# DLRM tower on one core: top-layer pieces spread over the block, twelve of sixteen sums on ScalarE, another chunk order

## The chip, the cores and the metric

One core of one Trainium2 chip runs the whole kernel. The metric is the device time of one execution in microseconds (us), from the runs of the kernel. All arithmetic is in float32.

## The reference

```python
e = jnp.stack([tbl_0[ids[:, 0]], ..., tbl_31[ids[:, 31]]], axis=1)   # 2048 x 32 x 64
idx_i, idx_j = np.triu_indices(32, k=1)                              # 496 pairs
left = jnp.einsum('bpd,pde->bpe', e[:, idx_i, :], W)                 # W: 496 x 64 x 64
z = jnp.sum(left * e[:, idx_j, :], axis=-1)                          # 2048 x 496
h = jnp.concatenate([z, dense_ctx], axis=1)                          # 2048 x 512
h = jnp.maximum(h @ W_top1 + b_top1, 0.0)                            # 512
h = jnp.maximum(h @ W_top2 + b_top2, 0.0)                            # 256
y = h @ W_top3                                                       # 1
```

Every sample looks up 32 fields of 64 numbers. Each of the 496 pairs of fields is combined through a 64x64 matrix of its own. The 496 results and 16 dense numbers go through three dense layers, called the top layer here.

## The kernel before

**Blocks.** The 2048 samples are worked on in five blocks of 128, 384, 512, 512 and 512 (`WIDE`), numbered 0 to 4. Within a block two fields share the 128 partitions, so there are 16 "pairs" of fields; block t, pair n is written t.n here.

**Gathers.** GpSimd (POOL, L451) issues one indirect DMA for each field and each 128 samples: 512 in all, 8 for each pair of a block of 512. Pairs 0 to 3 go to `kept`, the others to a ring of four `raw` buffers. TensorE transposes a pair into the PSUM tile `side` (`turn`, L486) and ScalarE copies it into `x` (`take_x`, L650).

**Steps.** Each block has two kinds of steps. A *near* step is two matmuls into PSUM tile `left` (L508, L509; four small ones at L499 to L505 for pairs inside a group) and one VectorE multiply into `prods` (L757); there are 76 in every block. A *cross* step is two matmuls (L522, L523) with the samples on the partitions, one VectorE multiply into `cprods` (L766), and then 16 sums of 64 columns each: the first `ACT_SEGS` on ScalarE, one ACTIVATE with an accumulator output for each (`sum_cross`, L664), the rest in one VectorE reduce (L781). There are 12 cross steps for each 128 samples, so 48 in a block of 512. `left` is a ring of three, `cprods` a ring of three (`CSLOTS`), `prods` a ring of eight.

**Periods.** After every fourth near step (`BURST`) TensorE adds the products of four earlier near steps over their columns into PSUM tile `z_sum` (`reduce`, L539). The steps from one such place to the next are called a *period* here. A block has 19, numbered 0 to 18: in a block of 512 periods 0 and 1 have no cross step, three have two and the other fourteen have three, beside four near steps. ScalarE copies `z_sum` into `z` after three chunks of sums (`take_z`); the third chunk is made of 28-row pieces between which 4 rows of the dense numbers stand, so its copy is four instructions (L678), and the dense numbers come in by four DMAs (`dense`, L388). A fourth chunk holds sums of cross steps, transposed by TensorE (`fourth`, L549) and copied by ScalarE (`take_fourth`, L685).

**Top layer.** The top layer of block t is cut into *pieces* of four matmuls that run during block t+1 in `side`: layer 1 (L563), layer 2 (L567), and at last layer 3 (L574). For a block of 512 there are 12 pieces of 256 columns and the last one, 13 in all; for blocks 0 and 1, 7 in all. ScalarE takes each result (`take_mlp`, L692, L696, L699). The top layer of block 4 has nothing to run beside: it is the tail (`finish`, L592).

**Order.** All queues follow one order that a planner, `schedule` (L96), writes ahead of time: it counts an estimated time of each engine forward and puts each step, transposition, piece and sum in its place. It allows at most one piece in a period:

```python
            if since == 4 and crossed and todo:
                pieces.setdefault((t, i, 1), []).append(todo.pop(0))
```

`since` counts steps from the last reduce, so a piece stands ahead of the fourth or so step of a period, and all pieces stand in the first periods of a block from period 1 on.

The tail of TensorE runs chunks 0 and 1 of layer 1, the last reduces, the transposes of the fourth chunk, then layer 1 of chunks 2 and 3:

```python
                for r in range(ROUNDS - BURST // 2, ROUNDS):
                    reduce(t, r)
                fourth(t)
                for c in range(2, CHUNKS):
                    for j in range(H1 // P):
                        last = layer1(t, j, c, tail_bank(j))
```

Of the kernel before, what the change touches and what calls it, by code (L numbers as in the profile page):

```python
# [13 lines left out]
P = 128  # L14
BATCH = 2048
F = 32
# [13 lines left out]
KEPT = 4  # L30
KEPT_COLS = KEPT * P
SEGS = 2 * 2 * KEPT
ACT_SEGS = 10
CROSSES = [(PAIRS - KEPT) * s for s in SUBS]
# [44 lines left out]
CHUNK_END = [sum(CHUNK_ROUNDS[:c + 1]) for c in range(SUMMED)]  # L79
CROSS_ROW = 12  # L80
DENSE_ROWS = 28
MLPS = H1 // P + H2 // P + 1
# [13 lines left out]
def schedule():  # L96
# [39 lines left out]
    for t in range(BLOCKS):  # L136
        here = []
        order.append(here)
        near, far, todo = 0, 0, list(PIECES[t - 1]) if t else []
        crossed = t == 0  # L140
        last, since = {}, -9

# [12 lines left out]
        for i in range(STEPS[t]):  # L155
# [11 lines left out]
            sum_up((t, i), CSLOTS)  # L167
            if since == 4 and crossed and todo:
                pieces.setdefault((t, i, 1), []).append(todo.pop(0))
                pe += 3.412 * WIDE[t - 1] / PARTS[t - 1] / BANK + 0.4  # L170
                act = max(act, pe) + 0.2 + WIDE[t - 1] / PARTS[t - 1] / 1200
# [77 lines left out]
def dlrm_kernel(nc, ids, tables, w_pairs, dense_t, w_top1, b_top1, w_top2, b_top2, w_top3,  # L249
                ident_in, sel_in, out):  # L250
    ctx = ExitStack()
    with ctx:
# [78 lines left out]

        def cz_col(t, k):
            n, s = far_of(t, k)
            return s * P + 32 * (n - KEPT) + CROSS_ROW if n < 8 else BANK + s * P + SEGS * (n - 8)

# [41 lines left out]
        def _(sp):  # L377
# [10 lines left out]
            def dense(t):  # L388
                if t >= 1:
                    sp.wait_ge(mlp_out, FIRST_LAYER[t - 1])  # L390
                for g in range(4):
                    p = 32 * g + DENSE_ROWS
                    sp.dma_start(z_chunk(t, 2, slice(p, p + 4)),
                                 dense_t[4 * g:4 * g + 4, FROM[t]:FROM[t] + WIDE[t]]).then_inc(dense_in, 16)

# [61 lines left out]
        def _(pe):  # L457
# [95 lines left out]
            def layer1(t, j, c, bank, h=0):  # L553
                if j == 0 and h == 0:
                    if c == 0 and t == 0:
                        pe.wait_ge(top_in, 16 * 5)
                    if c < SUMMED:
                        pe.wait_ge(z_ready, t * SUMMED + c + 1)
                    else:
                        pe.wait_ge(fourth_ready, t + 1)  # L560
                    if c == 2:
                        pe.wait_ge(dense_in, (t + 1) * 4 * 16)
                return nc.tensor.matmul(bank, w1[:, c * H1 + j * P:c * H1 + (j + 1) * P], part(t, h, z_chunk(t, c)),  # L563
                                        start=(c == 0), stop=(c == CHUNKS - 1))

# [13 lines left out]
            def top(t, o, h):  # L579
                side_free()  # L580
                bank = side[:, 0:WIDE[t] // PARTS[t]]
                if o == H1 // P and h == 0:
                    pe.wait_ge(mlp_taken, FIRST_LAYER[t])
                if o == MLPS - 1:
                    pe.wait_ge(mlp_taken, TOPS[t + 1] - 1)
                    last = layer3(t)
                else:
                    for c in range(H1 // P):
                        last = layer1(t, o, c, bank, h) if o < H1 // P else layer2(t, o - H1 // P, c, bank, h)
                last.then_inc(mlp_out, 1)  # L590

            def finish(t):  # L592
                for j in range(H1 // P):
                    if j % 2 == 0:
                        pe.wait_ge(prods_ready, START[-1] - 2 + j // 2)
                    for c in range(2):
                        layer1(t, j, c, tail_bank(j))
                for r in range(ROUNDS - BURST // 2, ROUNDS):
                    reduce(t, r)
                fourth(t)  # L600
                for c in range(2, CHUNKS):
                    for j in range(H1 // P):
                        last = layer1(t, j, c, tail_bank(j))
                        if c == CHUNKS - 1:
                            last.then_inc(mlp_out, 1)
# [38 lines left out]
        def _(act):  # L644
# [7 lines left out]
            def sum_cross(t, k):  # L652
# [8 lines left out]
                for e in range(ACT_SEGS):  # L661
                    c = cz_col(t, k) + e
                    one = cprods_segs(CSTART[t] + k, e, e + 1)
# [3 lines left out]
            def take_z(t, c):  # L667
# [3 lines left out]
                if c == 2 and t >= 1:  # L671
                    act.wait_ge(mlp_out, FIRST_LAYER[t - 1])
                if c < 2:
                    last = nc.scalar.copy(z_chunk(t, c), z_sum[:, 0:WIDE[t]])
                else:
                    for g in range(4):
                        rows = slice(32 * g, 32 * g + DENSE_ROWS)
                        last = nc.scalar.copy(z_chunk(t, c, rows), z_sum[rows, 0:WIDE[t]])  # L678
                last.then_inc(z_ready, 1)

# [49 lines left out]
            t = BLOCKS - 1  # L730
            sum_up((BLOCKS, 0))
            take_z(t, SUMMED - 1)
            take_fourth(t)
            for j in range(H1 // P):
# [6 lines left out]
        def _(dve):  # L741
# [29 lines left out]
            def sum_cross(t, k):  # L771
# [5 lines left out]
                if t >= 1 and s == 0 and n == 8:  # L777
                    dve.wait_ge(fourth_turned, t)
                dve.wait_ge(prods_ready, FAR_DONE[t][k])
                c = cz_col(t, k)  # L780
                nc.vector.tensor_reduce(cz[:, c + ACT_SEGS:c + SEGS],  # L781
                                        cprods_segs(CSTART[t] + k, ACT_SEGS, SEGS).rearrange("p (a n) -> p a n", n=D),
# [92 lines left out]
```

## Time and profile before

| | |
|---|---|
| median of 3 runs | 819.06 us (817.74 to 820.74) |
| the profiled execution's own time | 819.76 us |
| its span, first to last instruction | 818.0 us |
| PE, DVE, ACT, POOL busy | 777.7, 668.0, 542.1, 483.5 us |
| granted TensorE clock, mean over the span | 0.998 |

Busy times are of one profiled execution. PE is TensorE, DVE is VectorE, ACT is ScalarE, POOL is GpSimd. Matmuls are pipelined and their ends are modelled, so a PE that is busy all through a stretch may still have room; the start-to-start distance of its matmuls tells its pace. Each float32 matmul shows as two instructions. The VectorE's last multiply of a period ends at 414.50 us for block 2's last period, at 602.14 us for block 3's and at 787.18 us for block 4's; stretches are cut at such ends.

### The profile page before, as it was taken

To read this page: it belongs to the slowest core of one execution; us is meant where nothing else is said; L and a number is where in the kernel's file an instruction comes from. 1 tells how busy PE (TensorE), PEld (TensorE's weight loads), DVE (VectorE), ACT (ScalarE), POOL (GpSimd) and SP (SyncE) were. 2 spreads that over 40 slices of the span, in tenths; PEclk is the share of its full clock that TensorE was granted. 3 is DMA by queue.
4 is the path that set the end of the run, shared out by engine and by line. 5 is a ranking of instruction groups with operands and counts; after the bars stand their busy time and mean duration, and the time that the engine had idled before them with its cause. 6 is when DMAs were issued, how large, how long until landed. Compare 5 with 4: busy or idle time off the path is not lost.

```text
span 818.0 us, 15664 instructions
## 1 busy us (share of the span) xinstructions
PE 777.7 (95%) x4592; PEld 323.7 (40%) x4592; DVE 668.0 (82%) x765; ACT 542.1 (66%) x4003; POOL 483.5 (59%) x516
## 2 busy tenths in 40 slices
PE   2888989999999999999999999999999999999997
PEld 1455434433433433333334444442334444442333
DVE  1667786999977789999978888889987988989950
ACT  1545494678747578678855786778765776867852
POOL 6777777777777777777777777774477720000000
PEclk9999999999999999999999999999999999999999
DMA  5761211212122121121122121111022110001000
GB/s 131 247 208 36 47 46 28 46 28 48 27 54 53 27 54 27 28 54 27 29 52 53 28 52 28 27 27 47 14 54 53 27 37 1 2 1 29 1 1 1
DMA packets 27286, 36.42 MB, mean 45 GB/s; under 512 B 10592, under 2 KB 13840, under 8 KB 27072
## 3 DMA queue, kind: packets, MB, share of 16 engines
q0 software_dynamic: 16384, 16.81, 10.5%
q1 hardware_dynamic: 10528, 18.50, 7.6%
q8 instruction: 37, 0.61, 0.3%
q14 instruction: 49, 0.40, 0.1%
q10 hardware_dynamic: 288, 0.10, 0.1%
HBM read 26.97 MB, written 0.01 MB: 33 GB/s over the span
## 4 chain that ended last, share of the span: by engine, by line
PE 50%; POOL 29%; issue 13%; DVE 5%; ACT 1%; DMA 1%; POOLq 0%; DVEq 0%; ACTq 0%
POOL raw L451 20%; PE left L508 16%; PE left L522 12%; POOL kept L451 9%; PE z_sum L539 9%; PE side L563 4%; PE side L486 2%; DVE prods L757 2%; PE left L563 2%; PE side L567 2%; DVE cprods L766 2%; PE left L499 1%; DVE cz L781 1%; ACT cprods L664 1%; PE left L567 1%
## 5 line engine op out<-in xcount | busy, mean ns | idle before, releaser
L664 ACT ACTIVATE cprods<-cprods 128x64 f32<-128x64 f32 x1920 | 460.1, 243 | 64.7 <-DVE cprods L766 64.6
L451 POOL DMA_INDIRECT raw<-in_tbl,idx x384 | 362.3, 944 | 135.4 <-issue 114.4
L757 DVE TENSOR_TENSOR prods<-left,x 128x1024 f32<-128x1024 f32 (+2 forms) x360 | 351.5, 1004 | 61.3 <-PE left L509 52.5
L664 ACT ACTIVATION_READ_ACCUMULATOR cprods<-cprods 128x1 f32 x1920 | 361.8, 188 | 0.0
L508 PE MATMUL left<-x,w 64*128 64x512 f32 (+2 forms) x720 | 306.0, 528 | 8.2 <-DVE cprods L766 6.6
L509 PE MATMUL left<-x,w 64*128 64x512 f32 (+2 forms) x720 | 306.2, 528 | 0.0
L766 DVE TENSOR_TENSOR cprods<-left,kept 128x1024 f32<-128x1024 f32 x192 | 233.8, 1219 | 52.2 <-PE left L523 43.5
L522 PE MATMUL left<-w,x 64*128 64x512 f32 x384 | 207.9, 624 | 4.6 <-DVE cprods L766 1.7
L523 PE MATMUL left<-w,x 64*128 64x512 f32 x384 | 208.4, 625 | 0.0
L508 PEld LDWEIGHTS left<-x,w 64*128 64x128 f32 x720 | 119.1, 188 | 167.9 <-issue 82.4
L539 PE MATMUL z_sum<-prods,sel 128*32 128x512 f32 (+2 forms) x1520 | 150.8, 515 | 0.0
L451 POOL DMA_INDIRECT kept<-in_tbl,idx x128 | 120.9, 945 | 42.0 <-issue 38.4
L509 PEld LDWEIGHTS left<-x,w 64*128 64x128 f32 x720 | 119.1, 188 | 0.0
L650 ACT COPY x<-side 128x512 f32<-128x512 f32 (+2 forms) x80 | 39.8, 498 | 105.3 <-PE side L486 104.8
L522 PEld LDWEIGHTS left<-w,x 64*128 64x128 f32 x384 | 62.2, 187 | 114.5 <-issue 62.0
L781 DVE TENSOR_REDUCE cz<-cprods 128x6 f32<-128x384 f32 x192 | 94.8, 544 | 0.0
L539 PEld LDWEIGHTS z_sum<-prods,sel 128*32 128x32 f32 x1520 | 39.1, 109 | 69.9 <-issue 59.3
L523 PEld LDWEIGHTS left<-w,x 64*128 64x128 f32 x384 | 62.2, 187 | 0.0
L563 PE MATMUL side<-z,w 128*128 128x256 f32 (+2 forms) x192 | 47.9, 392 | 2.2 <-ACT x L650 2.2
L563 PEld LDWEIGHTS side<-z,w 128*128 128x128 f32 x192 | 32.6, 190 | 25.2 <-issue 12.9
L486 PE MATMUL side<-ident,raw 128*128 128x128 f32 x192 | 34.4, 291 | 5.3 <-DMA raw<-in_tbl,idx 4.0
L486 PEld LDWEIGHTS side<-ident,raw 128*128 128x128 f32 x192 | 20.6, 141 | 43.9 <-issue 37.9
(37 smaller groups left out, 259.5 us busy)
## 6 DMA issues: line engine op xcount, KB each, us to landing
raw<-in_tbl,idx POOLq DMA_INDIRECT x384
mixed<-x SPq DMA_DIRECT2D x48, 128.0 KB
kept<-in_tbl,idx POOLq DMA_INDIRECT x128, 2.4
w<-in_w_pairs SPq DMA_DIRECT2D x2, 896.0 KB, 6.2
mixed<-x SPq DMA_DIRECT2D x16, 96.0 KB
w<-in_w_pairs SPq DMA_DIRECT2D x2, 640.0 KB, 4.0
w<-in_w_pairs SPq DMA_DIRECT2D x1, 1024.0 KB
w<-in_w_top SPq DMA_DIRECT2D x1, 1024.0 KB
```

Source lines behind the costliest of these rows:

```text
L451: pool.indirect_dma_start(rows, None, tables[2 * n + h], bass.IndirectOffsetOnAxis(ap=idx[:, i:i + 1], axis=0),).then_inc(landed, 16)
L486: last = nc.tensor.transpose(side[:, s * P:(s + 1) * P], rows, ident[:, :])
L508: nc.tensor.matmul(left_bank(u, 0, wide), w[low, c:c + P], x_pair(t, m, low), start=True, stop=True)
L509: nc.tensor.matmul(left_bank(u, 1, wide), w[high, c:c + P], x_pair(t, m, high), start=True, stop=True).then_inc(left_ready, 1)
L522: nc.tensor.matmul(left_bank(u, 0, BANK), x[low, cols], w[low, c:c + KEPT_COLS], start=True, stop=True)
L523: nc.tensor.matmul(left_bank(u, 1, BANK), x[high, cols], w[high, c:c + KEPT_COLS], start=True, stop=True).then_inc(left_ready, 1)
L539: last = nc.tensor.matmul(z_sum[32 * g:32 * g + 32, 0:WIDE[t]], sel[:, 30 - 2 * s:62 - 2 * s], moving, start=(s == 0 and c < 2), stop=(s = ...
L563: return nc.tensor.matmul(bank, w1[:, c * H1 + j * P:c * H1 + (j + 1) * P], part(t, h, z_chunk(t, c)), start=(c == 0), stop=(c == CHUNKS - 1))
L664: last = nc.scalar.activation(one, one, ACT.Copy, accum_out=cz[:, c:c + 1])
L757: nc.vector.tensor_tensor(prods_both(q, wide), left_both(u, wide), by, ALU.mult).then_inc(prods_ready, 1)
L766: nc.vector.tensor_tensor(cprods_segs(q, 0, SEGS).rearrange("p (a n) -> p a n", a=2), left_both(u, BANK), by.rearrange("p (a n) -> p a n", ...
L781: nc.vector.tensor_reduce(cz[:, c + ACT_SEGS:c + SEGS], cprods_segs(CSTART[t] + k, ACT_SEGS, SEGS).rearrange("p (a n) -> p a n", n=D), AXI ...
```

## The change

Four things change.

1. A piece stands one step later in its period (`since == 5`). Where more than 11 pieces are left to place, one is allowed only when the near steps done so far are ahead of an even spread over the block. In blocks 3 and 4 the 13 pieces then stand in periods 2 to 7, 9, 10, 12 to 14, 16 and 17, where they stood in periods 1 to 13. In blocks 1 and 2, with 7 pieces, they are not spread; in block 2 they stand in periods 2 to 8 where they stood in 1 to 7, in block 1 in periods 2, 3, 5 and 7 to 10 where they stood in 1 to 7.
2. `ACT_SEGS` is 12: ScalarE makes 12 sums of a cross step, VectorE's reduce 4 of 16. The planner counts with the new numbers, so that sums, some transpositions and some cross steps move too. In block 2 the transpositions of pairs 2.10 to 3.3 stand a period later, or nearly.
3. The rows of the third chunk are laid out anew (with `w_top1` to match): the 16 dense rows stand together at the end. ScalarE's copy of that chunk is one instruction of 112 rows, and the dense numbers come in by one DMA.
4. Layer 1 takes the chunks in the order 0, 1, 3, 2. In the tail the fourth chunk is transposed ahead of the last reduces, copied first, and multiplied first.

```diff
-ACT_SEGS = 10
+ACT_SEGS = 12
...
-CROSS_ROW = 12
-DENSE_ROWS = 28
+
+DENSE = 16
+DENSE_ROW = P - DENSE
+CROSS_ROWS = [r for r in range(DENSE_ROW) if r % 32 >= 2 * CHUNK_ROUNDS[-1]]
+
+Z_ORDER = [0, 1, 3, 2]
...
+        spread = (BURSTS - 1) / len(todo) if len(todo) > H1 // P + MLPS else 0
...
-            if since == 4 and crossed and todo:
+            if since == 5 and crossed and todo and near // BURST > spread * (len(PIECES[t - 1]) - len(todo)):
...
-                for g in range(4):
-                    p = 32 * g + DENSE_ROWS
-                    sp.dma_start(z_chunk(t, 2, slice(p, p + 4)),
-                                 dense_t[4 * g:4 * g + 4, FROM[t]:FROM[t] + WIDE[t]]).then_inc(dense_in, 16)
+                sp.dma_start(z_chunk(t, 2, slice(DENSE_ROW, P)),
+                             dense_t[:, FROM[t]:FROM[t] + WIDE[t]]).then_inc(dense_in, 16)
...
-                    for c in range(2):
+                    for c in Z_ORDER[:2]:
                         layer1(t, j, c, tail_bank(j))
+                fourth(t)
                 for r in range(ROUNDS - BURST // 2, ROUNDS):
                     reduce(t, r)
-                fourth(t)
-                for c in range(2, CHUNKS):
+                for c in Z_ORDER[2:]:
                     for j in range(H1 // P):
                         last = layer1(t, j, c, tail_bank(j))
-                        if c == CHUNKS - 1:
+                        if c == Z_ORDER[-1]:
                             last.then_inc(mlp_out, 1)
...
-                if c < 2:
-                    last = nc.scalar.copy(z_chunk(t, c), z_sum[:, 0:WIDE[t]])
-                else:
-                    for g in range(4):
-                        rows = slice(32 * g, 32 * g + DENSE_ROWS)
-                        last = nc.scalar.copy(z_chunk(t, c, rows), z_sum[rows, 0:WIDE[t]])
-                last.then_inc(z_ready, 1)
+                rows = slice(0, P if c < 2 else DENSE_ROW)
+                nc.scalar.copy(z_chunk(t, c, rows), z_sum[rows, 0:WIDE[t]]).then_inc(z_ready, 1)
...
             sum_up((BLOCKS, 0))
+            take_fourth(t)
             take_z(t, SUMMED - 1)
-            take_fourth(t)
```

TensorE's queue in block 4, period 14. L522 and L508 (after the change L526 and L512) are the first matmuls of a cross and a near step, L539 (L543) is the reduce that ends the period before. Before:

```order
L539 MATMUL z_sum<-prods,sel 32x512 x8
L522 MATMUL left<-w,x 128x512
L523 MATMUL left<-w,x 128x512
L508 MATMUL left<-x,w 128x512
L509 MATMUL left<-x,w 128x512
L508 MATMUL left<-x,w 128x512
L509 MATMUL left<-x,w 128x512
L522 MATMUL left<-w,x 128x512
L523 MATMUL left<-w,x 128x512
L508 MATMUL left<-x,w 128x512
L509 MATMUL left<-x,w 128x512
```

And in the changed kernel:

```order
L543 MATMUL z_sum<-prods,sel 32x512 x8
L526 MATMUL left<-w,x 128x512
L527 MATMUL left<-w,x 128x512
L512 MATMUL left<-x,w 128x512
L513 MATMUL left<-x,w 128x512
L512 MATMUL left<-x,w 128x512
L513 MATMUL left<-x,w 128x512
L526 MATMUL left<-w,x 128x512
L527 MATMUL left<-w,x 128x512
L571 MATMUL side<-h,w 128x256 x4
L512 MATMUL left<-x,w 128x512
L513 MATMUL left<-x,w 128x512
```

A piece of layer 2 (L571) now stands in a period that had none.

ScalarE's queue in block 4, over period 4: sums of cross steps (L664, after the change L668), a top-layer result (L692, L691) and a transposed pair (L650, L654). Before:

```order
L650 COPY x<-side 128x512 [waits prods_ready,x_turned]
L664 ACTIVATE cprods,cz<-cprods 128x64 [waits prods_ready]
L664 ACTIVATE cprods,cz<-cprods 128x64 x9
L664 ACTIVATE cprods,cz<-cprods 128x64 [waits prods_ready]
L664 ACTIVATE cprods,cz<-cprods 128x64 x9
L692 ACTIVATE h<-side,b 128x256 [waits mlp_out]
L664 ACTIVATE cprods,cz<-cprods 128x64 [waits prods_ready]
L664 ACTIVATE cprods,cz<-cprods 128x64 x9
L650 COPY x<-side 128x512 [waits prods_ready,x_turned]
```

And in the changed kernel:

```order
L654 COPY x<-side 128x512 [waits prods_ready,x_turned]
L668 ACTIVATE cprods,cz<-cprods 128x64 [waits prods_ready]
L668 ACTIVATE cprods,cz<-cprods 128x64 x11
L668 ACTIVATE cprods,cz<-cprods 128x64 [waits prods_ready]
L668 ACTIVATE cprods,cz<-cprods 128x64 x11
L691 ACTIVATE h<-side,b 128x256 [waits mlp_out]
L668 ACTIVATE cprods,cz<-cprods 128x64 [waits prods_ready]
L668 ACTIVATE cprods,cz<-cprods 128x64 x11
L654 COPY x<-side 128x512 [waits prods_ready,x_turned]
```

The sequence is the same, each group of sums is two longer.

TensorE's queue in the tail, as one piece of before (first) and of the change (second), from the last reduce of the loop on:

```order
L539 MATMUL z_sum<-prods,sel 32x512 x8
L563 MATMUL left<-z,w 128x512 x8
L539 MATMUL z_sum<-prods,sel 32x512 x8
L549 MATMUL side<-ident,cz 128x128 x4
L563 MATMUL left<-z,w 128x512 x8
L567 MATMUL left<-h,w 128x512 x8
L574 MATMUL side<-z,w 1x128 x8
```

```order
L543 MATMUL z_sum<-prods,sel 32x512 x8
L567 MATMUL left<-z,w 128x512 x8
L553 MATMUL side<-ident,cz 128x128 x4
L543 MATMUL z_sum<-prods,sel 32x512 x8
L567 MATMUL left<-z,w 128x512 x8
L571 MATMUL left<-h,w 128x512 x8
L578 MATMUL side<-z,w 1x128 x8
```

The transposes of the fourth chunk have moved ahead of the last reduces; the second group of layer 1 holds chunks 3 and 2 where it held 2 and 3.

## Rows read from the trace of the kernel before

**Rows 1.** Page, part 1: busy us (share of the span), instructions
```profile
PE 777.7 (95%) x4592; PEld 323.7 (40%) x4592; DVE 668.0 (82%) x765; ACT 542.1 (66%) x4003; POOL 483.5 (59%) x516
```

**Rows 2.** Stretches, blocks 2, 3, 4: length, then busy of each engine, clock, DMA
```profile
228.83:414.50 185.67, 184.27 (x959) 66.73 (x955) 164.14 (x172) 130.52 (x977) 140.26 (x150) 1.00 0.18 39
414.50:602.14 187.64, 187.17 (x1008) 76.23 (x1004) 165.04 (x173) 134.21 (x998) 128.90 (x137) 1.00 0.17 37
602.14:787.18 185.04, 184.40 (x981) 73.50 (x978) 164.67 (x173) 132.96 (x1010) 44.67 (x48) 1.00 0.09 21
```

**Rows 3.** Stretches: two periods with pieces; block 3 after its pieces; block 4 likewise
```profile
450.80:472.39 21.59, 21.59 (x116) 9.32 (x116) 18.96 (x21) 16.11 (x123) 16.41 (x18) 1.00 0.17 35
556.02:602.14 46.12, 45.65 (x240) 15.11 (x236) 45.11 (x50) 34.06 (x269) 21.80 (x24) 1.00 0.09 18
741.61:787.18 45.57, 44.93 (x229) 14.15 (x226) 45.01 (x49) 34.78 (x283) 0.00 (x0) 1.00 0.01 1
```

**Rows 4.** Timeline of DVE, block 2, one period without a piece: start, us, what
```profile
329.64 1.22 DVE L757 TENSOR_TENSOR prods<-left,x 128x1024 f32<-128x1024 f32 x1
330.77 1.46 DVE L781 TENSOR_REDUCE cz<-cprods 128x6 f32<-128x384 f32 x3
...
337.93 1.22 DVE L766 TENSOR_TENSOR cprods<-left,kept 128x1024 f32<-128x1024 f32 x1
339.06 1.22 DVE L757 TENSOR_TENSOR prods<-left,x 128x1024 f32<-128x1024 f32 x1
```

**Rows 5.** Chain that ended last, blocks 2 and 3: start, us, what
```profile
367.23 2.40 ACT cprods L664 x20
...
380.94 0.42 PE left L522
...
383.64 1.85 PE z_sum L539 x16
...
392.50 0.59 PE side L486 x4
...
402.53 0.89 PE z_sum L535 x8
...
424.15 1.93 PE side L563 x8
```

**Rows 6.** Groups of instructions, layer 1 of block 1 (384 columns): busy, mean ns | idle before
```profile
L563 PE MATMUL side<-z,w 128*128 128x384 f32 x32 | 11.4, 499 | 0.0
```

**Rows 7.** Waits, whole span: us in total, times, longest
```profile
ACT x L650 <- PE side L486: 104.8, 62, 5.9
...
ACT h L692 <- PE side L563: 39.5, 19, 4.4
```

**Rows 8.** Timeline of DVE, block 1, period 2 (eight cross steps)
```profile
107.05 1.23 DVE L766 TENSOR_TENSOR cprods<-left,kept 128x1024 f32<-128x1024 f32 x1 [1.16 <-ACT cprods L664]
...
111.82 1.23 DVE L766 TENSOR_TENSOR cprods<-left,kept 128x1024 f32<-128x1024 f32 x1 [1.04 <-ACT cprods L664]
```

**Rows 9.** Chain that ended last, gather of pair 3.3: start, us, what
```profile
363.24 2.67 DMA kept<-in_tbl,idx
...
366.65 0.59 ACT x L650
```

**Rows 10.** Timeline of PE and ACT in the tail, with the idle time ahead
```profile
786.71 7.13 PE L563 MATMUL left<-z,w 128*128 128x512 f32 x16
...
795.63 0.66 PE L549 MATMUL side<-ident,cz 128*128 128x128 f32 x4
798.16 8.83 PE L563 MATMUL left<-z,w 128*128 128x512 f32 x16 [1.87 <-ACT z L678]
```

**Rows 11.** Timeline of ACT in the tail: its last sum, then the copies
```profile
788.37 0.24 ACT L664 ACTIVATE cprods<-cprods 128x64 f32<-128x64 f32 x1
795.77 2.34 ACT L678 COPY z<-z_sum 28x512 f32<-28x512 f32 x4 [7.07 <-PE z_sum L539]
798.13 0.58 ACT L685 COPY z<-side 128x512 f32<-128x512 f32 x1
```

**Rows 12.** Stretch of the tail after that idle time: its seventh number is the granted clock
```profile
798.88:802.30 3.42, 3.42 (x5) 1.35 (x5) 0.00 (x0) 0.00 (x0) 0.00 (x0) 0.50 0.00 0
```

More of the change, by code:

```diff
@@ L330, in cprods_segs, with cz_cols @@
             return cprods[:, c + first * D:c + last * D]
-        def cz_col(t, k):
+        def cz_cols(t, k):
             n, s = far_of(t, k)
-            return s * P + 32 * (n - KEPT) + CROSS_ROW if n < 8 else BANK + s * P + SEGS * (n - 8)
+            return [s * P + r for r in CROSS_ROWS[SEGS * (n - KEPT):SEGS * (n - KEPT + 1)]] if n < 8 else \
+                [BANK + s * P + SEGS * (n - 8) + e for e in range(SEGS)]
         def raw_number(g):
@@ L561, in layer1 @@
                     if c == 2:
-                        pe.wait_ge(dense_in, (t + 1) * 4 * 16)
+                        pe.wait_ge(dense_in, (t + 1) * 16)
                 return nc.tensor.matmul(bank, w1[:, c * H1 + j * P:c * H1 + (j + 1) * P], part(t, h, z_chunk(t, c)),
-                                        start=(c == 0), stop=(c == CHUNKS - 1))
+                                        start=(c == Z_ORDER[0]), stop=(c == Z_ORDER[-1]))
             def layer2(t, j, c, bank, h=0):
@@ L587, in top @@
                 else:
-                    for c in range(H1 // P):
-                        last = layer1(t, o, c, bank, h) if o < H1 // P else layer2(t, o - H1 // P, c, bank, h)
+                    for k, c in enumerate(Z_ORDER):
+                        last = layer1(t, o, c, bank, h) if o < H1 // P else layer2(t, o - H1 // P, k, bank, h)
                 last.then_inc(mlp_out, 1)
@@ L661, in sum_cross @@
                 for e in range(ACT_SEGS):
-                    c = cz_col(t, k) + e
+                    c = cz_cols(t, k)[e]
                     one = cprods_segs(CSTART[t] + k, e, e + 1)
@@ L779, in sum_cross @@
                 dve.wait_ge(prods_ready, FAR_DONE[t][k])
-                c = cz_col(t, k)
-                nc.vector.tensor_reduce(cz[:, c + ACT_SEGS:c + SEGS],
+                c = cz_cols(t, k)[ACT_SEGS]
+                nc.vector.tensor_reduce(cz[:, c:c + SEGS - ACT_SEGS],
                                         cprods_segs(CSTART[t] + k, ACT_SEGS, SEGS).rearrange("p (a n) -> p a n", n=D),
@@ L837 @@
     for n in range(KEPT, PAIRS):
-        row = 2 * P + 32 * (n - KEPT) + CROSS_ROW if n < 8 else 3 * P + SEGS * (n - 8)
         for a in range(2):
             for f in range(2 * KEPT):
+                e = a * 2 * KEPT + f
+                row = 2 * P + CROSS_ROWS[SEGS * (n - KEPT) + e] if n < 8 else 3 * P + SEGS * (n - 8) + e
                 p = pair_number(f, 2 * n + a)
                 w_pairs[a * D:(a + 1) * D, CROSS_COL[n] + f * D:CROSS_COL[n] + (f + 1) * D] = w[p].T
-                w_top1[row + a * 2 * KEPT + f] = w_in[p]
-    for g in range(4):
-        row = 2 * P + 32 * g + DENSE_ROWS
-        w_top1[row:row + 4] = w_in[F * (F - 1) // 2 + 4 * g:F * (F - 1) // 2 + 4 * g + 4]
+                w_top1[row] = w_in[p]
+    row = 2 * P + DENSE_ROW
+    w_top1[row:row + DENSE] = w_in[F * (F - 1) // 2:]
     sel = np.zeros((P, 62), w.dtype)
```

## The prediction

> **What bounds the kernel now.** I read the page's busy times first. PE is busy for 95% of the span, DVE for 82%, ACT for 66% [rows 1]. That alone suggests a kernel that TensorE sets throughout. The stretches say it is not so. Where a period has a piece of the top layer, PE has no idle time and two periods take 21.59 us, 10.8 each, with DVE busy for only 18.96 of them [rows 3]: TensorE sets the pace. Where a period has none, DVE is busy for 45.11 of 46.12 us in block 3 and for 45.01 of 45.57 in block 4 [rows 3]: VectorE sets the pace, and PE only looks busy because its matmuls wait inside their modelled ends. DVE's own timeline shows such a period: seven multiplies and three reduces start over 9.42 us without a gap, 329.64 to 339.06 [rows 4].
>
> So a block is made of two halves with different bounds, and each half wastes what the other lacks. GpSimd is a third bound: the chain runs through gathers until pair 3.3, which landed 363.24 + 2.67 = 365.9 and was copied at 366.65 [rows 9]. Up to there the gathers leave little room, after it they leave much. The tail is a fourth stage: PE stands idle for 1.87 us while ScalarE makes four copies in 2.34 us [rows 10, 11].
>
> **TensorE's need.** I price a block by what TensorE must do. A period with a piece and a transposed pair takes 10.8 us. A piece takes 1.93 us, and I take 2.0 with the changes of weights around it; a transposed pair takes 0.6; a cross step is two matmul pairs at 0.42, so 0.86 [rows 5]. A period of three cross steps with neither piece nor pair thus needs 10.8 - 2.0 - 0.6 = 8.2 us, one of two cross steps 7.3, one of none 5.6. A block of 512 has 14, 3 and 2 of these: 14 x 8.2 + 3 x 7.3 + 2 x 5.6 = 147.9. To this come 0.6 for the fourth chunk's transposes (by the pair's row) and 0.9 for the third chunk's (L535) [rows 5].
> - Block 3: 147.9 + 1.5 + twelve pieces at 2.0 + 0.9 for the small last one + 16 pairs at 0.6 = 183.9. Measured: 187.64 [rows 2]. TensorE wastes 3.7.
> - Block 4 has 10 pairs, so it needs 180.3. Measured 185.04 [rows 2]: 4.7 wasted.
> - Block 2's pieces are 384 columns wide: 11.4 us for four of them, 2.85 each [rows 6]. With six of these, the small one, 17 pairs and 0.4 less for its narrower first reduce it needs 147.9 + 1.5 + 17.1 + 0.9 + 10.2 - 0.4 = 177.2. Measured 185.67 [rows 2]: 8.5 wasted.
>
> **Part 1 and 2: spreading, and twelve sums.** The pieces themselves cost the same wherever they stand. What changes is what stands beside them. A piece moved from a TensorE-paced period saves its 2.0 there; in a VectorE-paced one it costs 2.0 less the room, 9.42 - 8.8 = 0.6 with a pair and 1.2 without.
>
> VectorE's reduce shrinks from 384 to 256 elements. No row has that size. Three reduces take 1.46, so 0.49 each for 384 elements, and a multiply of 1024 starts 1.13 after the one before [rows 4]; between these lies 0.64 us for 640 elements, 1.0 ns each, so 128 fewer save 0.13. The bounds are nothing (all of it fixed cost) and 0.16 (a third of 0.49). I take 0.13, by the line between two rows. A full period of VectorE falls from 9.42 to 9.42 - 0.39 = 9.0, against TensorE's 8.8 with a pair and no piece.
>
> ScalarE pays. Ten sums take 2.40 in the chain, 0.24 each, read-out included [rows 5]. Twelve take 2.88; three cross steps 8.6, a pair's copy 0.5, a piece's result 0.5: 9.6 in a period with a piece, 9.1 without. Both lie beside TensorE's 10.8, and 9.1 beside VectorE's 9.0. That is close, but periods of two cross steps and those of a lone piece relieve ScalarE.
>
> Then by block:
> - Block 4: pieces in two of three periods leave only periods 8, 11, 15 and 18 without one, and there TensorE needs 8.8 or less where VectorE needs 9.0 or less. Of the 4.7 wasted I keep 0.6 for unevenness inside periods. Gain 4.1.
> - Block 3: the same, 3.7 - 0.6 = 3.1.
> - Block 2: its pieces are not spread, but nearly all of its later periods are VectorE-paced, and period 1 loses its piece. Eight periods keep 0.2 of VectorE over TensorE (1.6), and I keep 1.7 more, because here nothing but the reduce is faster and ScalarE is near its limit. 8.5 - 3.3 = 5.2. The transpositions of 2.10 to 3.3 stand a period later, so the gathers, which were just in time, get some 9 us of room.
> - Block 1: period 2 has eight cross steps in a row, and VectorE waits there for ScalarE's sums, 1.16 and 1.04 us [rows 8]. Five sums of 2.88 in place of 2.40 stand ahead of the last: 2.4 later. Against that, eleven later periods of two cross steps save 0.26 each, 2.9, and three pieces leave a stretch where TensorE set the pace. The gathers of block 2 cap the gain. Between 3 lost and 3 gained I take 0.6 gained.
> - Block 0: its end does not matter, since the gathers for block 1 come later. Zero; if they came earlier, a few tenths.
>
> The Trainium skill ("ScalarE: Activation LUTs", What ACT_TABLE_LOAD costs) gives an ACTIVATE with immediate scale and bias 186 ns + 0.833 per column and an overlap of 93 ns back to back, so an estimate of 0.146 us for one of 64 columns. The trace disagrees: with its accumulator read it costs 0.24 [rows 5]. By the page, twelve sums would cost 1.75, and the 2.4 us of block 1 would be 0.7.
>
> **Part 3 and 4: one copy, and the tail.** In blocks 0 to 3 the single copy frees ScalarE of some 1.5 us at a block's start, where it isn't the bound: nothing. In the tail the three copies fewer matter. Now PE ends its transposes at 795.63 + 0.66 = 796.29 and starts the next matmuls at 798.16 [rows 10]. In the changed order the fourth chunk is transposed ahead of the last reduces (1.85 us [rows 5]), and its copy of 0.58 [rows 11] is done beneath them. So layer 1 goes on at once with chunk 3 for 3.5 us, beneath which the third chunk's copy lies. The 1.87 go. The transposes need ScalarE's last sum, which ended at 788.6 [rows 11]; with longer sums that is up to 1.5 later, and the transposes come at 793.8.
>
> There is more. After the idle 1.87 us the granted clock was half, 1.2 GHz in place of 2.4, for 3.42 us [rows 12], and the sixteen matmul instructions took 8.83 where the sixteen before took 7.13 [rows 10]. Without the idle time I expect no fall: 1.7 back. Bounds for the tail: 1.9 (the clock falls anyway) and 3.8. I take 3.6.
>
> The dense DMAs (one in place of four for a block) are hidden: they are issued many periods ahead. SP's later wait for the last piece (period 17 in place of 13) has only the next block's first `mixed` loads behind it, which wait for period 18 anyway.
>
> **Sum.** 0.6 + 5.2 + 3.1 + 4.1 + 3.6 = 16.6 us. The profiled execution took 819.76, so 803.2. The median of the runs lies 0.7 lower, so my forecast is 802.5.
>
> **Rivals.**
> - *Gathers pace the front.* If blocks 1 and 2 still arrive at the gathers' pace, the 5.8 of these blocks are lost: 808. For it: the chain through POOL to 366 us [rows 9]. Against: pairs are now due a period later. 10%.
> - *ScalarE becomes the third bound.* The sums use up ScalarE's slack, so VectorE waits for a free `cprods` and TensorE for `side`. Block 2 then gains 2, block 1 loses 2.4, and a fifth of a microsecond in each of 26 periods of blocks 3 and 4 takes 5 of their 7.2: gain 2 - 2.4 + 2.2 + 3.6 = 5.4, so 814. For it: 9.1 against 9.0. 12%.
> - *ScalarE's waits stay: slower.* ScalarE waits in order, 62 times for a pair (104.8 us) and 19 times for a piece (39.5) [rows 7], 1.8 on average. A period with a piece has one of each, 3.6. If work fills them they vanish; if half remain, the period is 8.6 + 1.0 + 1.8 = 11.4, 0.6 over TensorE's 10.8. Over 26 periods that is 16, and of the gains only the tail's 3.6 stays: 832. It decides from the point where more than 1.2 us of waits are left. Against it: results are ready before ScalarE comes for them once it runs late, and TensorE has nearly three steps before it needs `side` again. 8%, a little for other mishaps included. ScalarE pays 0.24 for a sum by which VectorE saves 0.07. The Trainium skill ("ScalarE: Activation LUTs", Rules for kernel authors) tells to do adds on VectorE, not ScalarE; that rule speaks for this rival.
> - *The spread does nothing.* If TensorE and VectorE can't even out over periods, only the shorter reduce and the tail count. That would leave about 10 of the 16.6 (810); it is in the range of the forecast's own case.
>
> **Numbers.** Forecast 70%, the gathers 10%, ScalarE as bound 12%, slower 8%. The own bounds of the forecast reach from some 799 (most of the waste gone, block 1 gains 3) to 808 (reduce saves nothing). I give 799 to 812, which leaves out the slower case and most of ScalarE's. A measurement here can tell about 0.3%, 2.5 us. Faster 0.9, the same 0.03, slower 0.07.
>
> **What would show it.** Blocks 3 and 4 take about 184.5 and 181, block 2 about 180.5. Full DVE periods without a piece take 9.0. In the tail PE has no gap over 1 us and the clock stays full; from block 4's last multiply to the end it takes 27, not 31. ACT is busy some 90 us more. I am wrong if DVE's waits for ACT's sums grow by more than 5 us, or PE waits for ACT before `side` matmuls; and the front is wrong if POOL's gathers still end a few us ahead of the copies of 3.0 to 3.3.

## The result and the profile after

The changed kernel takes 814.84 us (median of 6 runs, 812.72 to 816.30); before, in the same session, took 819.70. The ratio is 0.9942 (95% interval 0.9926 to 0.9959), a gain of 0.6%. The forecast was 802.5, with a range of 799 to 812.

The page's first lines after, as [rows 1]:

```profile
span 813.6 us, 16402 instructions
PE 776.4 (95%) x4592; PEld 324.5 (40%) x4592; DVE 643.8 (79%) x765; ACT 621.6 (76%) x4756; POOL 484.6 (60%) x516
```

VectorE has 24.2 us less work and ScalarE 79.5 more (some 90 was forecast). The time did not follow. The stretches of blocks 1 to 4 after (length, then busy of PE, PEld, DVE, ACT and POOL, clock, DMA), as [rows 2]:

```profile
82.40:232.46 150.06, 141.36 (x901) 59.98 (x898) 120.50 (x148) 114.44 (x885) 113.50 (x120) 0.97 0.16 38
232.46:416.61 184.15, 183.53 (x959) 66.81 (x955) 158.03 (x173) 150.78 (x1161) 139.26 (x148) 1.00 0.17 39
416.61:603.73 187.12, 186.10 (x1008) 76.19 (x1004) 158.81 (x173) 154.52 (x1187) 129.29 (x137) 1.00 0.15 37
603.73:786.62 182.89, 182.81 (x981) 73.59 (x978) 158.92 (x174) 152.34 (x1193) 44.55 (x48) 1.00 0.09 22
```

| stage | before | after | gained | forecast |
|---|---|---|---|---|
| block 0 | 83.9 | 82.4 | 1.5 | 0 |
| block 1 | 144.9 | 150.1 | -5.2 | 0.6 |
| block 2 | 185.7 | 184.2 | 1.5 | 5.2 |
| block 3 | 187.6 | 187.1 | 0.5 | 3.1 |
| block 4 | 185.0 | 182.9 | 2.2 | 4.1 |
| tail | 30.8 | 27.0 | 3.8 | 3.6 |

The tail gave what was forecast. Blocks 2 to 4 gave 4.2 of 12.4, and block 1 lost nearly what block 0 and these gained.

**A period without a piece, after.** DVE's timeline in block 2, as [rows 4]:

```profile
333.54 1.06 DVE L780 TENSOR_REDUCE cz<-cprods 128x4 f32<-128x256 f32 x3
335.03 1.23 DVE L756 TENSOR_TENSOR prods<-left,x 128x1024 f32<-128x1024 f32 x1 [0.43 <-PE left L513]
...
338.44 1.22 DVE L765 TENSOR_TENSOR cprods<-left,kept 128x1024 f32<-128x1024 f32 x1
...
341.83 1.22 DVE L756 TENSOR_TENSOR prods<-left,x 128x1024 f32<-128x1024 f32 x1
```

The three reduces fell from 1.46 to 1.06 us, 0.13 each, as priced. But VectorE now waits 0.43 us for TensorE behind them, and the period takes 9.42 as before. TensorE, the same period:

```profile
333.79 0.69 PE L512 MATMUL left<-x,w 64*128 64x512 f32 x1
...
339.70 0.69 PE L512 MATMUL left<-x,w 64*128 64x512 f32 x1
...
340.76 0.66 PE L490 MATMUL side<-ident,raw 128*128 128x128 f32 x4
341.35 1.92 PE L543 MATMUL z_sum<-prods,sel 128*32 128x512 f32 x16
343.21 0.69 PE L512 MATMUL left<-x,w 64*128 64x512 f32 x1
```

Read together, the two views close a **loop**. `left` has three banks, so step 7 of a period must wait until VectorE has multiplied step 4, which ended at 338.44 + 1.22 = 339.66. TensorE starts step 7 at 339.70, transposes the pair from 340.76, reduces from 341.35 and reaches the next period's first step at 343.21. VectorE gets that step 1.24 later (in the period shown 333.79 to 335.03). From 339.66 that makes 4.8 us. Then VectorE multiplies steps 1 to 4, from 335.03 to 339.66: 4.6. The sum is 9.4, and VectorE's reduce is not in it. It lies beside TensorE's interruption. Before, VectorE's own need was 9.4 too, so one row fitted both readings.

The last period of block 2 bears this out. The transposes of the third chunk (L535, 0.9) stand in the interruption ahead of it; the period takes 10.34 us, 0.9 more than the 9.45 of the one before it, with ten sums and with twelve alike.

**Block 1, after.** The stretches of its periods 1 and 2, then of the two falls of the clock within them (the clock is the third number from the end):

```profile
87.41:97.33 9.92, 6.32 (x32) 2.20 (x32) 3.73 (x4) 0.96 (x2) 7.57 (x8) 0.73 0.12 28
97.33:119.52 22.19, 19.37 (x98) 7.47 (x90) 14.94 (x20) 18.05 (x146) 16.89 (x18) 0.89 0.16 36
91.98:98.80 6.82, 6.52 (x31) 1.91 (x31) 1.91 (x2) 0.48 (x1) 4.99 (x7) 0.50 0.11 24
109.04:112.46 3.42, 3.42 (x10) 1.37 (x12) 2.99 (x5) 3.42 (x30) 2.50 (x4) 0.50 0.14 29
```

The same two periods took 6.52 and 19.34 before. TensorE's timeline there names what was ahead of each fall:

```profile
92.28 0.90 PE L490 MATMUL side<-ident,raw 128*128 128x128 f32 x3 [3.60 <-DMA raw<-in_tbl,idx]
108.88 1.09 PE L526 MATMUL left<-w,x 64*128 64x512 f32 x1 [2.02 <-DVE cprods L765]
```

First it waited 3.60 us for pair 1.5's gather: the planner had put pair 0.11 a period later, the gathers start 1.3 later, and block 0's steps were done 1.5 earlier. At the end of that wait the clock fell, for 6.8 us. Later, at the full clock again, it stood 2.02 us behind VectorE's cross steps, and the clock fell for 3.4 more. Those steps wait for ScalarE's longer sums (1.84 here in place of 1.16 in [rows 8]):

```profile
107.60 1.23 DVE L765 TENSOR_TENSOR cprods<-left,kept 128x1024 f32<-128x1024 f32 x1 [1.84 <-ACT cprods L668]
```

**Waits for ScalarE, after**, over the whole span (total us, times, longest):

```profile
DVE cprods L765 <- ACT cprods L668: 4.0, 3, 1.8
DVE prods L756 <- ACT x L654: 3.3, 2, 1.6
PE side L490 <- ACT h L698: 1.0, 1, 1.0
```

The waits for sums are all in block 1 (before, there were 7.3 us of them in all). The second row is VectorE waiting for ScalarE's copies of pairs, twice in block 2. The last is TensorE at the end of block 3: ScalarE's sums ran without a gap up to 590.75 us, and its copy of the last top-layer result (L698) came late behind them, so a transposition waited 1.00 us for `side`. The period behind it took 11.39 us, where it took 10.34 in the run with the pieces in the same places and ten sums. The forecast had named such a wait as a sign of being wrong.

**The tail, after**, PE and ACT, as [rows 10, 11]:

```profile
793.12 0.60 PE L553 MATMUL side<-ident,cz 128*128 128x128 f32 x4
793.65 1.92 PE L543 MATMUL z_sum<-prods,sel 128*32 128x512 f32 x16
795.50 7.13 PE L567 MATMUL left<-z,w 128*128 128x512 f32 x16
```
```profile
793.76 0.59 ACT L684 COPY z<-side 128x512 f32<-128x512 f32 x1 [4.00 <-PE side L553]
795.64 0.59 ACT L678 COPY z<-z_sum 112x512 f32<-112x512 f32 x1 [1.30 <-PE z_sum L543]
```

No gap ahead of layer 1, and sixteen matmul instructions at the full clock in 7.13.

### The profile page after: what moved, and what is told of

The parts are those of the page before. It is cut to its first block, busy times and chain, and to the rows that moved or that the text cites. A ratio compares the mean times of both kernels' runs of the same rounds, so it can differ in the third digit from the quotient of the medians.

```text
span 813.6 us, 16402 instructions
## 1 busy us (share of the span) xinstructions
PE 776.4 (95%) x4592; PEld 324.5 (40%) x4592; DVE 643.8 (79%) x765; ACT 621.6 (76%) x4756; POOL 484.6 (60%) x516
## 4 chain that ended last, share of the span: by engine, by line
PE 84%; DVE 5%; ACT 5%; issue 2%; POOL 2%; DMA 1%; DVEq 0%; POOLq 0%; ACTq 0%
PE left L512 29%; PE left L526 20%; PE z_sum L543 17%; PE side L567 6%; PE side L490 4%; ACT cprods L668 4%; DVE cprods L765 3%; PE side L571 3%; PE left L503 2%; PE left L567 2%; POOL raw L455 2%; DVE prods L756 1%; DMA raw<-in_tbl,idx 1%; PE left L571 1%; PE left L513 1%
## 5 line engine op out<-in xcount | busy, mean ns | idle before, releaser
L668 ACT ACTIVATE cprods<-cprods 128x64 f32<-128x64 f32 x2304 | 551.7, 245 | 32.0 <-DVE cprods L765 31.9
L668 ACT ACTIVATION_READ_ACCUMULATOR cprods<-cprods 128x1 f32 x2304 | 439.7, 191 | 0.0
L512 PE MATMUL left<-x,w 64*128 64x512 f32 (+2 forms) x720 | 308.0, 530 | 6.0 <-DVE cprods L765 5.0
L526 PE MATMUL left<-w,x 64*128 64x512 f32 x384 | 207.0, 623 | 5.8 <-DVE cprods L765 4.0
L512 PEld LDWEIGHTS left<-x,w 64*128 64x128 f32 x720 | 118.8, 189 | 159.9 <-issue 88.0
L543 PE MATMUL z_sum<-prods,sel 128*32 128x512 f32 (+2 forms) x1520 | 152.1, 518 | 0.0
L526 PEld LDWEIGHTS left<-w,x 64*128 64x128 f32 x384 | 63.5, 188 | 116.5 <-issue 55.2
L654 ACT COPY x<-side 128x512 f32<-128x512 f32 (+2 forms) x80 | 39.6, 496 | 84.3 <-PE side L490 84.1
L780 DVE TENSOR_REDUCE cz<-cprods 128x4 f32<-128x256 f32 x192 | 69.2, 409 | 0.0
L543 PEld LDWEIGHTS z_sum<-prods,sel 128*32 128x32 f32 x1520 | 39.3, 110 | 71.8 <-issue 55.6
L527 PEld LDWEIGHTS left<-w,x 64*128 64x128 f32 x384 | 63.4, 188 | 0.0
```

Of the source, the lines that this page charges most:

```text
L512: nc.tensor.matmul(left_bank(u, 0, wide), w[low, c:c + P], x_pair(t, m, low), start=True, stop=True)
L526: nc.tensor.matmul(left_bank(u, 0, BANK), x[low, cols], w[low, c:c + KEPT_COLS], start=True, stop=True)
L527: nc.tensor.matmul(left_bank(u, 1, BANK), x[high, cols], w[high, c:c + KEPT_COLS], start=True, stop=True).then_inc(left_ready, 1)
L543: last = nc.tensor.matmul(z_sum[32 * g:32 * g + 32, 0:WIDE[t]], sel[:, 30 - 2 * s:62 - 2 * s], moving, start=(s == 0 and c < 2), stop=(s = ...
L668: last = nc.scalar.activation(one, one, ACT.Copy, accum_out=cz[:, c:c + 1])
L780: nc.vector.tensor_reduce(cz[:, c:c + SEGS - ACT_SEGS], cprods_segs(CSTART[t] + k, ACT_SEGS, SEGS).rearrange("p (a n) -> p a n", n=D), AXI ...
```

## The experiments

Two theories stood against each other for a period without a piece. The *forecast's*: it goes at the larger of VectorE's need (9.0) and TensorE's (8.8). The *loop*: 9.4, unless TensorE's interruption is cut. Every run is compared with the kernel before on the same chip; the chips differ between runs, so changed kernels are best compared by their ratios and by the stages of their traces. Of each edit the main lines are shown.

**Parts of the change, one at a time.** The tail's order alone:

```diff
+                fourth(t)
                 for r in range(ROUNDS - BURST // 2, ROUNDS):
                     reduce(t, r)
-                fourth(t)
-                for c in range(2, CHUNKS):
+                for c in Z_ORDER[2:]:
```


> The kernel before with the tail's new order alone (chunk 3 before chunk 2, its transposes ahead of the last reduces), four copies of the third chunk kept. If the gap of 1.87 us and the half clock after it are what the tail gives back, the span falls by 3.5 to 3.8 us and no half clock shows in the tail, although the four copies stay. If the single copy mattered, less than 2 us.

816.24 us, ratio 0.9958 (0.9943 to 0.9974). The tail took 27.0 in place of 30.8, as in the changed kernel, with the four copies kept (the span fell by 3.2 only, since the front happened to be 0.6 longer):

```profile
796.82 2.34 ACT L679 COPY z<-z_sum 28x512 f32<-28x512 f32 x4 [1.30 <-PE z_sum L540]
```

They lie beneath chunk 3's matmuls. In the tail the order is the gain, the single copy is none.

Twelve sums in the old order of every queue (the planner's two costs are left at ten sums):

```diff
-ACT_SEGS = 10
+ACT_SEGS = 12
+PLANNED = 10
```

> The kernel before with 12 sums on ScalarE, every queue in the old order. Forecast's theory (periods without a piece go at VectorE's need): those periods fall from 9.42 to 9.0 us, some 9 us less in blocks 2 to 4, block 1 up to 2.4 more, so 5 to 7 us faster. Loop theory (such a period is a loop: the last step waits for a left bank, then TensorE does step, pair, both reduces and the next first step, then VectorE four multiplies; 4.9 + 4.5 = 9.4 whatever VectorE's reduce takes): those periods stay within 0.05 of 9.42, VectorE idles 0.4 in each, blocks 2 to 4 unchanged, block 1 1 to 3 us longer, the whole 0 to 3 us slower.

823.08 us, ratio 1.0047 (1.0029 to 1.0065): slower. A period of block 2, then block 1:

```profile
335.68:345.10 9.42, 9.41 (x52) 3.15 (x48) 8.99 (x11) 9.18 (x74) 7.29 (x8) 1.00 0.16 29
85.15:234.07 148.92, 137.28 (x903) 59.57 (x897) 120.47 (x147) 115.52 (x885) 112.61 (x120) 0.99 0.19 39
```

VectorE is busy for 8.99 of 9.42, so its need is not what holds the period. Block 1 is 4.0 longer. Blocks 2 to 4 gained 1.6, 0.8 and 1.5: the loop has no effect where no pair is transposed, and there periods fell from 9.30 to 8.90. The loop's "unchanged" was too strict for those, and both totals missed: 5 to 7 us faster, and 0 to 3 slower, where 4.0 slower was measured. Block 1's period 2, with the eight cross steps, grew from 19.3 to 21.7, the 2.4 that the forecast had priced, with one fall of the clock (3.4 us) in it; periods 3 and 4 grew by 1.0 and 1.4. The profiled execution (821.1) was the fastest of these runs.

The pieces' new places alone:

```diff
-            if since == 4 and crossed and todo:
+            if since == 5 and crossed and todo and near // BURST > spread * (len(PIECES[t - 1]) - len(todo)):
```


> The kernel before with the pieces' new places alone (ten sums, old tail). Forecast's theory: a moved piece costs 2.0 less the room, 5 us gained over blocks 3 and 4. Loop theory: a piece adds 1.35 to a period with a pair wherever it stands and 0.9 to one without, so block 3 within 0.6 us of before and block 4 about 2 us shorter; in block 1 TensorE idles without its piece in period 1, the clock falls, 2 to 4 us longer; the whole within 2 us of before.

815.24 us, ratio 0.9956 (0.9942 to 0.9969). Block 3 took 186.3 and block 4 183.4, 1.3 and 1.6 less than before, and block 1 144.5: it did not lose, and its clock stayed full. The first is between the theories, the last is a miss, and so is the total, 3.9 faster where "within 2 us" was expected. The periods show what moving a piece is worth. In block 3 periods 1, 8 and 11 lost their piece and fell by 1.3, 1.0 and 1.0 us, not by the forecast's 2.0; periods 14, 16 and 17 got one and grew by 1.0, 1.0 and 0.3. The tail took 29.1, and here the same 1.87 us of idle time stood ahead of it without a fall of the clock:

```profile
795.31 7.13 PE L564 MATMUL left<-z,w 128*128 128x512 f32 x16 [1.87 <-ACT z L679]
```

So some 2 us of the tail's 3.8 (29.1 to 27.0) come with the order alone, the other 1.7 hang on whether the clock falls.

Spread and tail together, ten sums kept:

> The kernel before with the spread pieces and the tail's order, ten sums kept. If the twelve sums cost block 1 some 4 us and give back 1.5, this is faster than the changed kernel: 811 to 813. If the parts don't add, 815 as the spread alone.

813.78 us, ratio 0.9927 (0.9911 to 0.9943), where 811 to 813 was expected. This is no slower than the whole change (0.9942): the twelve sums, as the change makes them, bring nothing.

**Block 1.** First the changed kernel with block 1's pieces a step earlier:

```diff
-            if since == 5 and crossed and todo and
+            if since == (4 if t == 1 else 5) and crossed and todo and
```

> The changed kernel with block 1's pieces one step earlier in their period again, so that one stands in period 1, where TensorE stood idle for 3.6 us and the clock then fell for 6.8 us. If that idle time and clock are the cause of block 1's 5 us, the half clock after 92 us goes and block 1 ends 2 to 4 us earlier. If ScalarE's longer sums in the row of eight cross steps are the cause, it ends within 1 us of the changed kernel's.

821.20 us, ratio 1.0024 (1.0012 to 1.0036). Block 1 took 154.0, longer still. The piece stands behind pair 1.5's transposes in the queue, so it could not fill the wait for the gather: 3.58 us of idle time stayed, and the clock was at half twice, 6.8 and 10.2 us. It fell once more in block 2, for 3.4 us after an idle time of 1.80. The expectation was wrong, and this run alone names no cause. The second attempt starts from the kernel with spread and tail and sets the sums for each block, in the planner too:

```diff
-ACT_SEGS = 10
+ACT_SEGS = [10, 10, 12, 12, 12]
```

> Spread and tail, ten sums in blocks 0 and 1, twelve in blocks 2 to 4, no split. Against spread and tail with ten sums everywhere (813.8): loop theory 0 to 1.5 us faster, since only periods without piece and pair go by VectorE's need. Forecast's theory: 4 to 5 us faster. Against the changed kernel: if twelve sums in blocks 0 and 1 are its loss, block 1 at 144 to 145 in place of 150, no half clock before 110 us.

813.68 us, ratio 0.9934 (0.9919 to 0.9949). Its blocks 1 and 2:

```profile
84.66:229.05 144.39, 137.39 (x903) 58.69 (x898) 124.55 (x147) 98.93 (x742) 109.21 (x116) 1.00 0.18 39
229.05:414.90 185.85, 183.47 (x959) 66.78 (x955) 158.30 (x172) 151.51 (x1161) 140.58 (x149) 1.00 0.18 39
```

Block 1 is back at 144.4, the clock full. It differs from the changed kernel in the sums of blocks 0 and 1 (and in the order that the planner makes with them) and in the third chunk's rows. With the run of the twelve sums alone (148.9, every queue in the old order) it shows that twelve sums in blocks 0 and 1 are the loss, 4.0 of it without any move in the queues. Only part came back in the total: block 2 ends at 414.9 here and at 416.6 in the changed kernel, whose block 0 was shorter by 2.3 and block 2 by 1.7. And twelve sums in blocks 2 to 4 gave nothing that could be told from ten (ratio 0.9934 against 0.9927), not the 4 to 5 us of the forecast's theory. By stages they gave 0.9 and 0.5 in blocks 2 and 4 and lost 0.8 in block 3, where TensorE's wait of 1.0 us for that late copy stands again.

**The loop.** A test that changes only TensorE's interruption: one reduce round after every second near step, in place of two after every fourth. The work is the same.

```diff
-                    if k % BURST != BURST - 1:
-                        continue
-                    serve((t, i, 2))
+                    if k % BURST == BURST - 1:
+                        serve((t, i, 2))
+                    if k % 2:
+                        r = k // 2 - 2
...
```

In the kernel before (ten sums):

> The kernel before, one reduce round after every second near step in place of two after every fourth, the same work. Loop theory: TensorE's interruption of the loop is halved, but VectorE's own need with ten sums is 9.39, so periods without a piece stay at 9.4; periods with a piece are TensorE's pace and pay 0.1 to 0.2 for one more change between kinds of matmuls, 3 to 6 us more in all. Rival (TensorE's own need in a period without a piece is 9.4, no loop): these periods grow by 0.1 to 0.2 too, as much as those with a piece.

In the changed kernel (twelve):

> The changed kernel with the same splitting. Loop theory: with twelve sums VectorE needs 8.99, the loop with half the interruption is shorter than that, so periods without a piece fall from 9.45 to 9.0 to 9.1; with a piece 0.1 to 0.2 more; the whole 2 us faster to 2 us slower than the changed kernel. Rival (TensorE's own need): no period gets shorter, 5 to 8 us slower. Rival (ScalarE sets 9.45): no period without a piece gets shorter either, ScalarE busy to the full.

824.56 us (ratio 1.0056, 1.0040 to 1.0071) and 818.19 us (0.9978, 0.9966 to 0.9990). The same period of block 2, without a piece, first ten sums, then twelve:

```profile
329.98:339.28 9.30, 9.30 (x52) 3.12 (x50) 9.30 (x12) 7.78 (x62) 7.17 (x8) 1.00 0.16 28
```
```profile
334.83:343.82 8.99, 8.99 (x52) 3.21 (x50) 8.99 (x11) 8.99 (x74) 6.86 (x8) 1.00 0.16 27
```

With half the interruption VectorE is busy throughout, 9.30 of 9.30 and 8.99 of 8.99. Both rivals fall: TensorE can do this period in 8.99, and ScalarE, busy for 8.99 of it too, does not hold it at 9.4. The price lies in the periods with a piece: period 4 of block 3 rose from 10.78 to 11.11 in the changed kernel. So the whole is slower than the kernel without the split, as expected with ten sums; with twelve it is 3 us slower than the changed kernel (818.19 against 814.84), where 2 was the most expected. The same with spread, tail and ten sums in blocks 0 and 1:

> Spread, tail, ten sums in blocks 0 and 1, twelve in blocks 2 to 4, reduces split. Loop theory: block 1 as before (145), the periods of block 2 without a piece at 9.0 to 9.1, so block 2 2 to 4 us shorter than in the kernel with spread and tail alone, less the price of splitting beside pieces; the whole 806 to 812. If splitting costs more than the loop gives, 813 to 818.

817.73 us, ratio 0.9981 (0.9971 to 0.9992): the price again. Blocks 3 and 4 took 189.2 and 186.9, 2.9 and 3.5 more than with spread and tail alone, and block 2 took 186.5, not the 2 to 4 less that the loop theory gave it.

**Splitting only where no piece stands.** The kernel with spread and tail, sums `[10, 10, 12, 12, 12]`, and

```diff
+WHOLE = {(t, PERIOD[t][i]) for t, i, w in PIECE_AT}
...
+                        rounds = range(2 * b - 2 if (t, b) in WHOLE else 2 * b - 1, 2 * b)
+                    elif k % 2 and (t, b) not in WHOLE:
+                        rounds = [2 * b - 2]
```


> As c_mix, but the reduces are split only in periods without a piece. Loop theory: these keep the 9.0 that the split gave them, the others go back from 11.1 to 10.8, so blocks 2, 3 and 4 each come 1 to 3 us under the kernel with spread and tail alone: 807 to 811 in all, under before and the changed kernel. Rival: the splits' price was not in the periods with a piece, 815 or more.

811.05 us, ratio 0.9896 (0.9880 to 0.9911), near the expected total. But not where it was expected: blocks 2, 3 and 4 took 185.8, 187.0 and 182.9, within 0.1 of the same kernel without the split. In block 2 a fall of the clock hides a gain: its period 3 took 14.8 us with it and 13.1 in the kernel without the split. The same with the pieces in their old places:

> The same with the pieces in their old places (periods 1 to 13): 810 to 813. If it is as fast as the kernel with spread pieces, the spread is worth nothing once the loop is shortened; by the trace of the spread alone it is worth some 3 us in blocks 3 and 4.

809.80 us, ratio 0.9880 (0.9862 to 0.9898): the fastest of all, ahead of the change and of before. Its runs (809.48 to 810.21) and those of the spread one (810.54 to 811.35) don't overlap, so with the split the spread brings nothing: block 3 took 186.2 in place of 187.0, block 4 183.5 in place of 182.9. The expected 3 us for the spread were a miss. Block 2 did not gain (186.3): TensorE waits for a gather in it,

```profile
264.83 0.66 PE L490 MATMUL side<-ident,raw 128*128 128x128 f32 x4 [1.81 <-DMA raw<-in_tbl,idx]
```

after which the clock was at half for 3.4 us. At last the split without the sums:

> As d_front (809.8), but ten sums everywhere. Loop theory: without the shorter reduce VectorE's own need of 9.3 to 9.4 holds the periods without a piece, so the split alone gives at most 0.15 in each, 2 us in all: 813.5 to 815.5, against 816.2 with the tail's order alone. Rival (the split itself is the gain, the sums idle): 809.5 to 811.

813.66 us, ratio 0.9926 (0.9909 to 0.9943). Against the tail's order alone (816.24) the split gives 2.6 and split and sums 6.4. The stages say where, and it is not where the loop theory had it:

| stage | tail's order alone | with the split, ten sums | with split and twelve sums in blocks 2 to 4 |
|---|---|---|---|
| block 0 | 84.3 | 83.1 | 83.2 |
| block 1 | 145.0 | 143.1 | 143.1 |
| block 2 | 185.8 | 186.8 | 186.3 |
| block 3 | 187.6 | 187.3 | 186.2 |
| block 4 | 185.0 | 185.3 | 183.5 |
| tail | 27.0 | 26.1 | 26.2 |

The split alone gave 3.9 in blocks 0 and 1 and the tail, and lost 0.8 in blocks 2 to 4, where a wait for a gather made block 2's period 4 1.4 longer. In block 1 the full periods with two cross steps fell from 7.03 to 6.74 by it, where the twelve sums had left them at 7.03: there the loop alone is the bound. The sums gave 3.4 in blocks 2 to 4 with the split, or 5.1 without the fall of the clock behind that gather (period 4 took 15.2 against 13.5), and 3.9 there without the split (old order). So over whole blocks the two need each other for some 1.2 us. In the full period with a pair it is plain: 9.42 with the sums alone, 9.30 with the split alone, 8.99 with both. Other periods grow beside it; in block 2 the period that now also holds the third chunk's transposes rose from 9.45 to 10.05.

## Why the prediction was wrong

- **What bounds the kernel.** Right that periods with a piece go at TensorE's pace; most stayed near 10.8. Right for a period with neither piece nor pair: with the shorter reduce it fell from 9.30 to 8.90. Wrong for a period with a pair: "VectorE sets the pace" was read from a busy share of 98 to 99% and a timeline without a gap, and a loop of the same length, 9.4, stood behind it.
- **The overlap of the two needs.** This is the step that failed. The forecast let a period without a piece go at the larger of VectorE's need (9.0) and TensorE's (8.8). A full period with a pair took 9.42 in the changed kernel, with VectorE idle for 0.43, because TensorE cannot start the later steps before VectorE frees `left` banks, and VectorE cannot go on while TensorE transposes and reduces. TensorE's need of 8.8 itself is not refuted: with half the interruption it did the period in 8.99, and VectorE was the bound. Six such periods in block 2 at 0.43 each make 2.6 of the 3.7 missing there, by my estimate.
- **The waste, and moving pieces.** The 3.7, 4.7 and 8.5 us called wasted were not there to be had. Taking a piece out of a TensorE-paced period was to save 2.0 and saved 1.0 to 1.3, since the period then goes at the loop's or VectorE's pace. Spreading gave 1.3 and 1.6 in blocks 3 and 4. But the loop is not all of it: with split, sums and the old places these blocks won only 1.4 and 1.6 against before. In block 3 1.0 of the missing 2.6 is TensorE's wait for ScalarE. The rest of what blocks 3 and 4 lack is open: of the periods left without a piece, number 8 took 9.8 in both, more than either theory gives.
- **The shorter reduce.** Its price was right (0.13 forecast, 0.13 measured), its place on the path wrong in full periods with a pair. Twelve sums cost ScalarE 0.24 each as priced.
- **Block 1.** The 2.4 for the row of cross steps was seen and came; the change's planner then moved pair 0.11 and with it every gather, and the clock fell twice. The 2.9 to be saved was not there: the loop holds these periods. I had set 3 lost as the bound; 5.2 was lost.
- **Block 0** gained 1.5 that was set at nothing or a few tenths; no run isolates it.
- **Block 2's gathers.** The rival spoke of the changed kernel's front, and there it was not the cause: the pairs 3.0 to 3.3 were copied 12 to 16 us after their gathers ended. A faster front meets it earlier in block 2, as the wait of 1.81 us shows.
- **The tail.** Right in mechanism and size, 3.6 forecast, 3.8 measured. Its 1.7 for the clock is not certain in each execution, and the order alone makes it.
- **ScalarE as the bound, and the slower rival.** The first rival's number, 814, is what was measured, and in part by its mechanism: ScalarE's longer sums are block 1's loss, and TensorE did wait for ScalarE before `side`, once. But the rival took 5 us from blocks 3 and 4 in small waits all along, and VectorE's waits for sums fell from 7.3 to 4.0 us, none after block 1. That the totals agree is luck. The slower rival did not come.
- **A side sum.** At the 0.146 us that the prediction estimates for a sum, five groups with two more each are 1.5 us, not 0.7. Nothing hung on it.

What stays open besides: how much of block 1's loss is the longer sums themselves and how much the clock that falls with the waits. No run had the one without the other.

## What to carry to other kernels

An engine that is busy for 99% of a period is a bound only if its work fills the path; price the loop through the ring of buffers too, from a freed bank through what the producer does before it refills to what the consumer does before it frees again, and take the larger. Two bounds of equal length hide each other in the period that has both: here 9.42 us fell to 9.30 or stayed by removing one, and to 8.99 by removing both. Then ask how many such periods there are, and read the gain stage by stage: a total that comes out as expected can come from other stages than the theory says. Where an engine leaves a loop to do other work, half the interruption twice can be better than the whole once, but only where that engine has room.

## What was not expected of the hardware

The granted clock fell to half after the same idle time of TensorE, 1.87 us, in three tails (before, the twelve sums alone, and the split with ten sums alone) and stayed full after it in a fourth (the pieces' new places alone). Idle times of TensorE early in block 2 went both ways too: after 1.76 and 1.81 us the clock fell for 3.4 us in the two kernels of the last part with twelve sums, after 1.78 it stayed full in the one with ten, and after 1.76 in the spread kernel without the split. What decides it, no run shows. Of the changed kernel's six runs the five with a mean clock of 0.993 or 0.994 took 814.07 to 816.30 us and the one with 0.998 took 812.72; in which stretch that one kept its clock is not traced.
